# A four-layer graph network on one core: a dense edge matrix read in column parts while it is still being filled, fp32 one-hot sums, and 32 by 32 VectorE transposes in the last layer

## What was changed

1. **Pass 0 in three column parts.** The loads of the left part (2048 columns, 8 KB rows, 13 slots of 2 blocks) wait only for the scatters that can reach its columns, those of the middle part (768 columns, 3 KB rows, 5 slots of 5 blocks) for more, those of the right part (768, with the ext columns) for all. The two counts are computed on DVE from the inputs (`needed`); with these inputs they come to 272 and 384 of 416 tiles. The wait for the end of agg stays in front of all three. The ext columns' small products (`turn_ext`, `add_carried`), which lay inside pass 0, come at its end. Pass 1 reads right, left, middle. Slots grow to 2 MB.
2. **fp32 sums.** In rel and agg each tile takes two fp32 matmuls (stationary: the gathered rows with a column of ones, 65 columns; moving: 128 columns of an fp32 one-hot) in place of eight bf16 ones. The splits are gone; ACT copies rows in the agg pass's stead, and the softmax weight is multiplied into the one-hot (`weighted_hots`, one tensor_scalar with two operations for each tile). The sums come out as [65, nodes]; 7 bank copies and 25 matmuls (`turn_nodes`) turn them back after each pass. In rel, PE frees the gathered rows in two shares, and the key comparison's results pass through one bank (`dups_read`). `look_up` takes two fp32 matmuls for six bf16 ones.
3. **Quad columns.** Six more small DVE operations permute the column part of the key for the 16 left column blocks, so that DVE's 32 by 32 transposes give [128 destinations, sources] there: 13 transposes of [128, 4096] fp32 (`turn_quad`), from slots that four DMAs of 32 partitions each fill with 2 KB rows. The other 12 column blocks ("plain", 6 KB rows, slots of 2 blocks) are still transposed on PE (300 transposes for 700) and copied by ACT alone. A group of 4 source blocks takes 2 quad slots and 2 plain slots, the whole ring.
4. **Two node parts.** Gates, layer norm and products run for 16 blocks while pass 1's middle part is still loaded, then for 9. The last layer's loads no longer wait for the store of the products, and the output is stored for each group.

The core of the diff:

```diff
+    SLOT = 8 * BANK
+    TALL = 16
+    LEFT = TALL * P
+    SIDE = 6 * P
     VG = 5
+    LG = SLOT // LEFT
...
+    SPANS = {"left": (0, LEFT, LG), "middle": (LEFT, SIDE, VG), "right": (LEFT + SIDE, SIDE, VG)}
+    ORDER = (("left", "middle", "right"), ("right", "left", "middle"))
+    PASS_SLOTS = LSLOTS + 2 * VSLOTS
+    NODE_PARTS = (slice(0, TALL), slice(TALL, NB))
...
-            def load_by_src(n):
...
+            def load_pass(k, reached):
...
+                n = k * PASS_SLOTS
+                for part in ORDER[k]:
+                    if reached is not None:
+                        for h in range(2):
+                            sp.wait_ge(scattered[h], reached[part])
+                    first, width, count = SPANS[part]
+                    for b0 in range(0, NB, count):
+                        b1 = min(b0 + count, NB)
+                        slot_free_for(n)
+                        sp.dma_start(slot_mem[:, n % SLOTS, 0:(b1 - b0) * width].rearrange("p (b c) -> p b c", b=b1 - b0),
+                                     cells[:, b0:b1, first:first + width]).then_inc(slot_here[n % SLOTS], 16)
+                        n += 1
+            def load_to_turn():
+                quads = pairs_by_src[0:CELLS, :].rearrange("(s p c) x -> p s (c x)", p=32, c=EXT)
+                plain = pairs_by_src[0:CELLS, :].rearrange("(b p c) x -> p b (c x)", p=P, c=EXT)
...
+                        s0, count = (g * GT * P + j * HALF_ROWS) // 32, quad_rows(g, j)
+                        for q in range(QUADS):
+                            sp.dma_start(slot_mem[q * 32:(q + 1) * 32, n % SLOTS, 0:count * BANK].rearrange("p (s c) -> p s c", s=count),
+                                         quads[:, s0:s0 + count, q * BANK:(q + 1) * BANK]).then_inc(slot_here[n % SLOTS], 16)
+                    else:
+                        b0 = g * GT + j * (GT // 2)
+                        b1 = min(b0 + GT // 2, NB)
+                        sp.dma_start(slot_mem[:, n % SLOTS, 0:(b1 - b0) * PLAIN * P].rearrange("p (b c) -> p b c", b=b1 - b0),
+                                     plain[:, b0:b1, LEFT:EXT]).then_inc(slot_here[n % SLOTS], 16)
...
+            sp.wait_ge(needed_ready, 1)
+            load_pass(0, {"left": sp.value_load(needed[0:1, 0:1], min_val=16 * H, max_val=16 * T // 2),
+                          "middle": sp.value_load(needed[0:1, 1:2], min_val=16 * H, max_val=16 * T // 2),
+                          "right": 16 * T // 2})
+            load_pass(1, None)
+            load_to_turn()
+            for g in range(NG):
+                b0, b1 = g * GT, min((g + 1) * GT, NFULL)
+                sp.wait_ge(sums_added, g + 1)
+                if b1 > b0:
...
-                            there = acc[:, bass.ds(at[u] * D, 2 * D)]
-                            n, what = counted(it, h * H + u)
-                            counts_there = acc[:, bass.ds(at[u] * 3 + COUNTS, 6)]
                             for w in range(2):
-                                hot = onehot[h][:, u, w * P:(w + 1) * P]
-                                for k in range(3):
-                                    m = pe.matmul(there[:, w * D:(w + 1) * D], hot,
-                                                  parts[h][:, u, k * D:(k + 1) * D],
-                                                  start=False, stop=False, skip_group_check=True)
-                                m = pe.matmul(counts_there[:, 3 * w:3 * w + n], hot, what,
+                                m = pe.matmul(node_sums[:, bass.ds(at[u] * P + w * P, P)], rows[h][:, u, :],
+                                              onehot[h][:, u, w * P:(w + 1) * P],
                                               start=False, stop=False, skip_group_check=True)
                             if key == "rel":
-                                m = pe.matmul(work[0][:, 0:3 * NB], onehot_lo[h][:, u, :], hi_parts[h][:, u, :],
-                                              start=False, stop=False, skip_group_check=True)
-                                m = pe.matmul(work[2 + h][:, u * 7:(u + 1) * 7], eq[h][:, u, :],
+                                if u % (H // 2) == H // 2 - 1:
+                                    m.then_inc(rows_free[key], 1)
+                                m = pe.matmul(degree_bank[:, degree_at:degree_at + 3 * NB], onehot_lo[h][:, u, :],
+                                              hi_parts[h][:, u, :], start=False, stop=False, skip_group_check=True)
+                        if key == "rel":
+                            pe.wait_ge(dups_read, it * 2 + h + 2)
+                            for u in range(H):
+                                m = pe.matmul(dup_bank[:, u * 7:(u + 1) * 7], eq[h][:, u, :],
                                               dup_right[:, bass.ds(it * (2 * H) + (h * H + u), 1), :]
                                               .rearrange("p a c -> p (a c)"), start=True, stop=True, skip_group_check=True)
                         m.then_inc(slot_free[key], 1)
+            def turn_nodes(k):
+                pe.wait_ge(sums_by_act, (k + 1) * (MAIN // 2 + 1))
...
-                                for part in range(3):
-                                    m = pe.matmul(work[2 + h][:, u * D:(u + 1) * D],
...
+                                m = pe.matmul(work[2 + h][:, u * D:(u + 1) * D], onehot_t[h][:, w, u * P:(u + 1) * P],
+                                              there[:, w * D:(w + 1) * D], start=(w == 0), stop=False, skip_group_check=True)
...
+            add_left(0, lambda b: turn_extra(6, Hn, 0, 0, b))
+            add_side(LSLOTS, MIDDLE)
+            add_side(LSLOTS + VSLOTS, RIGHT)
+            turn_ext(0)
+            add_carried(0)
             turn_sums(0)
...
+            add_side(PASS_SLOTS, RIGHT)
+            pe.wait_ge(Tx1_ready, 1)
+            for i in range(QUADS):
+                clear(banks[i])
+            add_left(1, second_extra)
+            add_side(PASS_SLOTS + VSLOTS + LSLOTS, MIDDLE, True, lambda: last_products(0, range(QUADS)))
+            last_products(1, range(QUADS, MAIN + 1))
...
+            def turn_plain(g, c):
+                for j in range(4):
+                    n = g * PLAIN + c * 4 + j
+                    if n >= 4:
+                        pe.wait_ge(plain_copied, n - 3)
+                    for b in range(g * GT, min((g + 1) * GT, NB)):
+                        x, y = divmod(b - g * GT, GT // 2)
+                        slot = last_slot(g, "plain", x)
+                        if c == 0 and j == 0 and y == 0:
+                            pe.wait_ge(slot_here[slot % SLOTS], here_count(slot))
+                        at = (y * PLAIN + c * 4 + j) * P
+                        t = pe.transpose(banks[j][:, (b - g * GT) * P:(b - g * GT + 1) * P],
+                                         slot_mem[:, slot % SLOTS, at:at + P], ident[:, :])
...
+            def use_quads(g, c):
+                steps = -(-min(GT * P, NODES - g * GT * P) // HALF_ROWS) * TALL
+                for x in range(steps * c // 3, steps * (c + 1) // 3):
+                    j, cb = divmod(x, TALL)
+                    n = QUAD_SLOTS.index(last_slot(g, "quad", j))
+                    w = quad_rows(g, j) * 32
+                    if cb == 0:
+                        pe.wait_ge(cells_turned, n + 1)
+                    m = rows_times(work[g % 2][:, j * HALF_ROWS:j * HALF_ROWS + w], next_half(), support[:, cb, :],
+                                   turned_cells[:, n % TURNS, cb * w:(cb + 1) * w])
+                    if cb == TALL - 1:
+                        m.then_inc(cells_used, 1)
...
+            def weighted_hots():
+                with dve.Fori(0, IT) as it:
+                    for h in range(2):
+                        dve.wait_ge(slot_free["agg"], it * 2 + h + 1)
+                        for u in range(H):
+                            col = bass.ds(it * (2 * H) + (h * H + u), 1)
+                            o = dve.tensor_scalar(onehot[h][:, u, :], iota_bf[:, :], col_local[:, col], weight_e[:, col],
+                                                  ALU.is_equal, ALU.mult)
+                        o.then_inc(onehot_ready["agg"], 1)
...
+            then(dve.tensor_scalar(quad_i, col_i, 5, QUADS - 1, ALU.logical_shift_right, ALU.bitwise_and))
+            then(dve.scalar_tensor_tensor(moved, quad_i, float(-(LEFT // QUADS - 32) // (P - 32)), col_block, ALU.mult, ALU.add))
...
+            then(dve.tensor_reduce(needed_f[:, :], carry_f[0:1, :, :], AX.X, ALU.add))
...
+            def turn_quad(n):
+                g, _, j = LAST_SLOTS[QUAD_SLOTS[n] - 2 * PASS_SLOTS]
+                rows_, slot = quad_rows(g, j), QUAD_SLOTS[n]
+                dve.wait_ge(slot_here[slot % SLOTS], here_count(slot))
+                if n >= TURNS:
+                    dve.wait_ge(cells_used, n - TURNS + 1)
+                dve.transpose(turned_cells[:, n % TURNS, 0:rows_ * BANK].rearrange("p (b s c) -> p s b c", b=TALL, c=32),
```

(11 more changed lines are left out.)

931 lines of the change are left out of this document (498 added, 433 removed).

## What the kernel has to compute

```python
# L0: relation layer, 8 relations
msg = (h @ weight_r)[etype, src] / deg[dst];  M = segment_sum(msg, dst)
x += where(deg > 0, relu(0.2 * h + 0.8 * M), h)
# L1: attention over the edges that end in a node
e = tanh(concat(h[src], h[dst]) @ W_attn.T + b_attn) @ w_out
x += segment_sum(segment_softmax(e, dst)[:, None] * h[src], dst)
# L2: Chebyshev convolution of order 3 behind gates (hidden state zero)
w = -dis[src] * edge_weight * dis[dst]
Tx1 = propagate(h);  Tx2 = 2 * propagate(Tx1) - h
x += (1 - sigmoid(conv_z)) * tanh(conv_h)          # products of h, Tx1, Tx2 with weights
# L3: graph convolution
x += segment_sum(edge_weight[:, None] * (h @ weight)[dst], src) + bias
```

## Where the time went without the edit

| | |
|---|---|
| median of 3 executions | 2275.15 us (2265.02, 2275.15, 2275.22) |
| the profiled execution, its own time | 2265.1 us |
| its span, first to last instruction | 2263.1 us |
| mean granted TensorE clock | 0.608 |
| gathers of the relation pass | 50.9 to 614.1 us |
| gathers of the attention pass | 705.2 to 1234.4 us |
| scatters behind them | 1235.6 to 1724.3 us |
| sums of the agg pass end | 1593.0 us |
| pass 0, pass 1 over the matrix | 1732.4 to 1883.2, and to 2017.8 us |
| gates and products | to 2066.9 us |
| last layer and store | to 2263.1 us |

### One profiled run, no edit

One profiled execution on the slowest core, in us unless ns is written; L12 is line 12 of the kernel. 1 busy time (PEld: TensorE's weight loads), 2 busy tenths in 40 slices (PEclk: granted clock), 3 DMA queues, 4 the chain that ended last, 5 costly groups with the idle time before them and its releaser, 6 DMA issues.

```text
span 2263.1 us, 41844 instructions
## 1 busy us (share of the span) xinstructions
PE 1372.3 (61%) x12594; PEld 985.8 (44%) x12595; DVE 919.4 (41%) x2741; ACT 337.2 (15%) x625; POOL 1269.8 (56%) x1278
## 2 busy tenths in 40 slices
PE   4354544545424565656564688888102878866998
PEld 2354544445423454545443466666100323434554
DVE  5566675666772322222223655555300001033333
ACT  2111111111100221112111122222000000012332
POOL 1777777777667777777777777777774000000000
PEclk8555555555555555555555555555555998987999
DMA  6555545455302323222222000000003897845775
GB/s 191 154 156 155 170 136 167 146 163 164 98 10 70 80 75 79 74 78 75 80 74 58 1 0 0 1 0 0 1 0 136 327 357 310 318 176 186 256 246 157
DMA packets 159761, 278.78 MB, mean 123 GB/s; under 512 B 44399, under 2 KB 94635, under 8 KB 153323
## 3 DMA queue, kind: packets, MB, share of 16 engines
q1 hardware_dynamic: 119658, 236.94, 30.5%
q0 software_dynamic: 40064, 41.32, 8.1%
HBM read 221.87 MB, written 56.29 MB: 123 GB/s over the span
## 4 chain that ended last, share of the span: by engine, by line
POOL 48%; issue 22%; PE 16%; DMA 10%; ACT 2%; DVE 1%; POOLq 0%; SPq 0%; DVEq 0%; ACTq 0%
POOL row_ring L578 29%; POOL pairs_by_src L589 19%; DMA big<-pairs_by_src 6%; PE acc L1050 4%; PE work L1064 4%; PE acc L823 4%; DMA row_ring<-attention_rows,idx_ring 3%; PE work L823 2%; ACT big L706 1%; DMA relation_rows<-big 1%; ACT big L688 1%; DMA pairs_by_src<-dup_val,idx_by_src 0%; PE work L883 0%; PE work L1081 0%; DVE stage_mem L1467 0%
## 5 line engine op out<-in xcount | busy, mean ns | idle before, releaser
L783 PE MATMUL acc<-part_ring,hot_ring 128*128 128x64 bf16 x4992 | 504.7, 238 | 350.4 <-DVE part_ring L1146 301.4
L578 POOL DMA_INDIRECT row_ring<-relation_rows,idx_ring x416 | 432.4, 1040 | 178.0 <-issue 178.0
L589 POOL DMA_INDIRECT pairs_by_src<-dup_val,idx_by_src x416 | 428.7, 1031 | 151.1 <-issue 130.4
L783 PEld LDWEIGHTS acc<-part_ring,hot_ring 128*128 128x128 bf16 x4992 | 305.9, 117 | 395.9 <-issue 361.8
L578 POOL DMA_INDIRECT row_ring<-attention_rows,idx_ring x416 | 398.2, 957 | 132.2 <-issue 119.2
L814 PE MATMUL work<-attend_mem,hot_ring 128*128 x2496 | 325.6, 232 | 216.9 <-DVE hot_ring L1125 216.0
L814 PEld LDWEIGHTS work<-attend_mem,hot_ring 128*128 128x128 bf16 x2496 | 259.7, 104 | 283.5 <-issue 224.4
L1175 DVE TENSOR_SCALAR hot_ring<-iota_bf,col_local 128x256 bf16<-128x256 bf16 x832 | 215.9, 292 | 12.8 <-DVE rest L1140 12.8
L603 POOL DMA_INDIRECT hot_ring<-support_rows,ext_node x4 | 3.8, 960 | 335.8 <-DMA support_rows<-hot_ring 334.9
L1371 DVE TENSOR_TENSOR msg<-work,row_ring 128x512 f32<-128x512 f32 x52 | 35.9, 691 | 328.6 <-DMA row_ring<-attention_rows,idx_ring 283.4
L786 PE MATMUL acc<-ones_bf,hot_ring 128*128 128x1 bf16 x832 | 159.2, 191 | 0.0
(11 more groups left out here) (274 smaller groups left out, 1523.9 us busy)
## 6 DMA issues: line engine op xcount, KB each, us to landing
big<-pairs_by_src SPq DMA_DIRECT2D x50, 1536.0 KB, 9.7
pairs_by_src<-zeros SPq DMA_DIRECT2D x25, 1792.0 KB
big<-pairs_by_src SPq DMA_DIRECT2D x42, 1024.0 KB, 5.1
big<-key_rows SPq DMA_DIRECT2D x52, 512.0 KB
hot_ring<-local_rows SPq DMA_DIRECT2D x52, 256.0 KB, 3.4
big<-pairs_by_src SPq DMA_DIRECT2D x10, 1280.0 KB, 9.0
row_ring<-relation_rows,idx_ring POOLq DMA_INDIRECT x416
pairs_by_src<-dup_val,idx_by_src POOLq DMA_INDIRECT x416, 2.1
```

Of the source, the lines that this page charges most:

```text
L578: pool.indirect_dma_start(ring[h][:, u, 0:width], None, table, bass.IndirectOffsetOnAxis(ap=idx_ring[h][:, u:u + 1], axis=0),).then_inc(ga ...
L589: pool.indirect_dma_start(pairs_by_src, bass.IndirectOffsetOnAxis(ap=idx_by_src[:, t:t + 1], axis=0), pair_val[:, t:t + 1], None).then_inc ...
L783: m = pe.matmul(there[:, w * D:(w + 1) * D], hot, parts[h][:, u, k * D:(k + 1) * D], start=False, stop=False, skip_group_check=True)
```

## Timing with the edit

Change in run time: -7.6%.

The changed kernel takes 2097.56 us (median of 4 executions, 2095.99 to 2104.72), the one before 2272.83 in the same comparison; the ratio is 0.9241 with a 95% interval of 0.9208 to 0.9273. In a second comparison it was 2098.43 and 0.9235 (0.920 to 0.927). Forecast were 2098, and 2095.5 for the profiled execution, which took 2095.99.

A forecast was written before the change was run, and what follows sets the result against it. The prediction took POOL's serial indirect DMAs, up to the last scatter, as the bound. Its terms, -6 - 101.6 - 17 - 29 - 16 = -169.6, took the profile's 2265.1 to 2095.5 us, 2098 as median; range 2055 to 2130.

The forecast's parts named there:

- the overlap of left and middle part with them: Pass 0: left and middle loads run beside the scatters, only the right part comes behind the last one; -101.6 us.
- The rival of a cold agg pass: Agg pass: clock stays at 5 tenths, groups take 7.95 to 8.1 us; 2149 to 2157 us, chance 0.16.
- The limit of 7.0 us: Agg pass: a group may take up to 7.0 us, agg ending by 1626, before it delays the loads.
- +8 for concurrent loads: Scatters: 90 us of loads beside some 150 scatters may delay their issue; +8 us, ends 0 and +45.
- the second rival: Scatters held up in issue by the loads, 0.3 us on each of 150; 2135 us, chance 0.09.
- The relation pass: Relation pass: gathers speed up as L1146 and the split go, one-hots may eat some; -12 us, ends -35 and +60.
- the bound of +60: Relation pass: the upper end of its term, +60 us if PE became the bound.
- Gates: Gates and products: 16 of 25 blocks go beside the middle part's loads, 20 us left; -29 us.
- The last layer: Last layer: 27.5 us a group with 5.5 of stall, +8 for quad loads; 181 us for 196, -16.
- Dear fp32 matmuls: Rel and agg: fp32 stationary loads aren't hidden, 0.58 us for each matmul; 2300 to 2340 us, chance 0.05.
- parts without overlap: Pass 0: a load can't pass the wait in front of it, so parts don't overlap; 2197 us, chance 0.03.
- case "better": Undisturbed gathers (-35), pass 1 prefetch (-13), no plain slot stall (-33); 2045 us at best, chance 0.04 (under 2060).

The follow-up runs named there:

- all_wait: The changed kernel, but all three column parts of pass 0 wait for all scatters; 2181.02 us, ratio 0.9621.
- gates_late: The changed kernel, but PE does the first 16 blocks' gate products only after pass 1's last product; 2111.78 us, ratio 0.9313.
- the two finer runs: The changed kernel, quad slots filled by 8 or 16 smaller DMAs, order 0, 2, 1, 3 repeated; 2085.52 us (0.9222) and 2087.82 us (0.9235).
- agg48: The changed kernel with 48 matmuls for each agg group, each done three times; 2293.09 us, ratio 1.0118.

## Afterwards

### Why the prediction was right, and where it was not

**Right as a mechanism and in size.** The wait for scatters bounds the kernel, and the overlap of left and middle part with them is the largest term: 101.6 predicted, 98.7 measured, of which 89 go when all parts wait. The prediction's text gave 51 us from the last scatter to Tx1 as the sign to look for; its own terms make 57 (8 to the first load and 49.2), and 60.2 were measured. For the rest of the change only the cover of the gates (15 us) was taken away in a run; what pass 1 and the last layer gained is read from the timelines.

**The clock in agg.** Forecast warm; the granted clock was 0.93 in the window. The rival of a cold agg pass is out. The size was better than forecast: 3.54 us for a group and not 4.8, since 0.24 was 0.22 and the gap between groups, taken over from bf16 groups, did not stay. The limit of 7.0 us held: 6.11 costs nothing. It is no less right above: 10.48 cost 195 us where 52 x 3.48 = 181 follow from it; by that the limit was 0.3 us too high.

**The scatters.** -10 for the two-tensor operations that go was right in size (-9.6), though no run puts them back; +8 for concurrent loads was wrong, it is zero. The windows of the scatters alone, without and with loads (POOL busy and count, clock, DMA share, GB/s), and the landings from 1523 to 1590 us in the changed kernel and in all_wait:

```profile
1300.00:1500.00 200.00, 152.32 (x152) 0.88 0.02 0
1523.00:1590.00 67.00, 50.17 (x52) 0.90 0.97 392
...
DMA to landing us min/median/max: 2.1/5.6/6.3
...
DMA to landing us min/median/max: 2.1/2.1/2.2
```

0.965 us for each with 392 GB/s beside them. (The first window has 1.00, because a few scatters from 1442 to 1500 us, beside the last operations of the attention layer, take up to 2.4 us; those beside the agg matmuls take 0.971.) Landings take 5.6 us then on the median for 2.1 without loads, as the earlier trace rows let one expect, but this delay is hidden: a group of 8 is reused 16 scatters, 20 us, later. So the second rival is out. The Trainium skill, "DMA: Bandwidth & Descriptors", section "Queues, rings and completion order", fits the late landings; the step from there to later issues was mine, and failed.

**The relation pass: the step that failed.** "-12", measured +0.7. L1146 went and with it part of the long gathers, as predicted. But the prediction put the one-hots and the three part operations under "may eat some of it", and they ate all: 98 gathers of about 1.09 us, most of which go when the one-hots have half the width. The term was of the right kind, its gain was lost to a cost for which no row of before stood; the bound of +60 was not needed.

**Small terms with the wrong sign.** Transition (-6.1 for +1): the tail behind the last gather is shorter, 15.9 us from that gather's end to the first scatter for 20.7. That no split lies in it any more fits this; no run shows it. Attention (-4.7 for +3): the gathers' mean is 0.944 us for 0.955. Together with the scatters they gave 22 us more than predicted, and the relation pass and the gates took 25 back.

**Pass 1** -21.3 for -17: 113.3 us lies between 105 and 118. **Gates** -17.2 for -29: the working took 9/25 of 49 us as if nothing of part 0 were left. The rows above show that PE waits 5.21 us for DVE's bank copy, which stands behind part 0's layer norm, and the 9 blocks then need 26.7 us: 36% of the blocks take 54% of the 49.1 us that all 25 took. gates_late shows that what is covered is worth 15 us.

**The last layer.** 182.2 for 181 predicted, by another split. (181 for 196.2 is -15.2 and not the -16 in the sum.) The prediction had 27.5 us for a group from a late plain slot and a flat +8 for quad loads, which it expected mostly hidden. In the trace the loads set the pace (26.8 of 28.6 us). The Trainium skill, "SBUF — State Buffer", section "Door 1: The DMA port swizzle", says half the rate for 32 partitions in a row: the trace agrees, 217 GB/s beside 430, and 2 KB rows are not the cause, since the kernel before moved 2 KB rows to 128 partitions at 368. The prediction's sum by that rule was 31.3 us for a group, and its own 28.8; 28.6 were measured. That the alternation 0, 2, 1, 3 in smaller DMAs lifts the rate to 285 fits ports that are shared by partitions 0 to 63 and by 64 to 127. But the two finer runs changed order and size together, and none has small DMAs in the order 0, 1, 2, 3, so that a gain by size alone is not excluded. With the loads at 285 the group stays at 27.3 to 28.8 us and DMA idles, while SP waits for PE's transposes: by this the late plain slot is then the limit, about the 27.4 that the prediction worked out. Two limits lay within 5% of each other, which is why faster loads bring little. An earlier release of the plain slots was not tried.

**The rivals.** Cold agg, held-up scatters and parts without overlap are out by the rows above. Dear fp32 matmuls did not come, but agg48 shows the rival's mechanism in the agg pass at its price: 2293 us. The case "better" did not come: rel gave nothing, and the loads left no room in the last layer. Its three terms, put in place of the forecast's, make 2029 and not 2045.

### What to carry to other kernels

Where a long serial chain (here 1248 indirect DMAs) ends late, look for the consumers that need only part of its result: the overlap was worth more than all other parts together, and the faster sums were worth nothing once under their limit. A sum of nine terms can be met to 1 us with five of them off by 7 to 13; only a table of stretches shows it, and here the total was met by luck as far as those five cancel. And before speeding up the transfer that seems to set a pace, work out the next limit: here it lay about 1 us in 28 behind.

### What the runs showed of the hardware that was not expected

- Loads at 392 GB/s don't slow POOL's indirect scatters: 0.965 us each, though landings take 5.6 us on the median for 2.1.
- In the relation pass, gathers beside the fp32 one-hots of 256 columns take about 0.14 us more (1.084 for 0.941), at 128 columns 0.978. The same kind of operation costs gathers of the attention pass (0.948) and scatters (0.973) next to nothing. Beside three two-tensor bf16 products a gather takes up to 0.8 us more.
- Granted clock of the three passes: rel 0.74 with PE busy 300 of 540 us; att 0.50, the lower level, with PE busy 341 of 495 (16 look-up matmuls in about 7 us, then a pause of 1.7 to 4); agg 0.93 with PE busy 192 of 218.
- The same quad loads run at 217 GB/s in four DMAs of 512 KB for a slot, and with lower and upper 64 partitions in turn at about 242 in eight and 285 in sixteen; eight DMAs of 128 partitions from a source of [4, 32, 512] run at 101.
